# Score tiles of 64 by 64, earlier key projections, unread matmuls near the end, and another split of the last smoothings and roundings

## What was changed

- Scores: four copies of the queries, each with one head in four, so that one 64 x 64 matmul gives the scores of four heads (two per tile of queries in place of four). The copies are made in two halves of 512 positions.
- The key projections of entries 0 and 1 and the value projection of entry 0 stand ahead of the first linear attention, and the router's keys first of all; keys go to PSUM bank 1 in place of 2. The loads are put in another order.
- Unread matmuls (128 x 128 by 512, bf16), 33 in all, at seven places in TensorE's list near the end.
- Smoothings: both of entry 3 on GpSimd, the first of entry 2 on VectorE. Both roundings of entry 3 on ScalarE in place of VectorE. Entry 3's first result half is added on GpSimd. The output scale is a ScalarE operation.
- The lists of all engines are reordered around this, and the program is built with a smaller DMA scratch (2048).

```diff
+QUAD = 4
+WARM = 5
+SCRATCH = 2048
-        q_exp0 = sb("q_exp0", [P, NT, 2 * HD])
+        q_exp0 = sb("q_exp0", [P, NT, QUAD * HD])
+        v_bank = [1, 2, 2, 2]
+        QUADS = [slice(i * QUAD * HD, (i + 1) * QUAD * HD) for i in range(HEADS // QUAD)]
...
@@ sync: order of the loads
-            load_ctx(1); load_x(0); load_ctx(0); router; const; load_ctxT(0); gates; load_ctxT(1); load_x(1)
-            load_xT(0); aw; bw; const_bf; load_xT(1); load_x(3); load_ctxT(2); load_x(2); ...
+            router; const; load_ctx(0); load_ctx(1); load_x(0); load_ctxT(0); gates; load_ctxT(1); load_x(1)
+            aw; load_xT(0); load_x(2); load_xT(1); const_bf; bw; load_x(3); load_ctx(3); load_xT(2); ...
...
@@ scalar
-            def copy_q(b):
+            def copy_q(b, part):
                 act.wait_ge(q_mm, b + 1)
...
-                for u in range(2):
-                    A.activation(q_exp[b][:, :, u * HD:(u + 1) * HD], wide(ps_bc[b], 0).rearrange("p (i t) -> p i t", t=HD),
-                                 ACT.Identity, bias=q_bias[:, u:u + 1], scale=q_scale[:, u:u + 1]).then_inc(q_done, 1)
+                n = NT // 2
+                queries = ps_bc[b][:, part, :].rearrange("p (i t) -> p i t", t=HD)
+                for u in range(QUAD):
+                    A.activation(q_exp[b][:, part * n:(part + 1) * n, u * HD:(u + 1) * HD], queries, ACT.Identity,
+                                 bias=q_bias[:, u:u + 1], scale=q_scale[:, u:u + 1]).then_inc(q_done, 1)
+            def output_scale(c):
+                A.activation(qo[h][:, :], qs[h][:, 2:3], ACT.Copy, scale=tg[:, 3:4]).then_inc(qo_done[h], 1)
...
+            round_numbers(3, 0)
+            copy_whole(3, 0)
             tanh_gate(2)
-            copy_whole(3, 0)
+            round_numbers(3, 1)
             copy_whole(3, 1)
...
@@ tensor
             def project_k(a):
                 pe.wait_ge(ctx_loaded[a], 16)
-                pe.wait_ge(o0_done, a + 1)
-                halves(ps_a[a], 2, wk, ctx_in[a % 2][:, :], k_mm)
+                if a < 2:
+                    pe.wait_ge(const_in, 16)
+                else:
+                    pe.wait_ge(v_done, a)
+                    pe.wait_ge(sum_done[2], a)
+                if a == 1:
+                    pe.wait_ge(gk_done, 1)
+                halves(ps_a[a], 1, wk, ctx_in[a % 2][:, :], k_mm)
...
@@ scores
-                    for c in PAIRS:
+                    for c in QUADS:
                         mm = nc.tensor.matmul(ps[c, i * 2 * HD:(i + 1) * 2 * HD], q_exp[b][c, t, :],
                                               k_pad[b % 2][c, t * HD:(t + 2) * HD], start=False, stop=(i == TPB - 1))
...
+            def hold_clock(n):
+                pe.wait_ge(sum_done[3], 3)
+                for _ in range(WARM):
+                    nc.tensor.matmul(half_b[:, 0, :], ident_b, win, start=True, stop=True)
+            def hold_early(g):
+                pe.wait_ge(sub_done, GROUPS * 3 + g + 1)
+                for _ in range(WARM - 1):
+                    nc.tensor.matmul(half_a[:, g, :], ident_b, win, start=True, stop=True)
...
-            spread_max(0)
-            spread_max(1)
-            router_keys()
-            keys_values(0)
-            keys_values(1)
-            out0(0)
-            out0(1)
-            project_k(0)
-            project_k(1)
-            turn_x1(0)
-            rank_down(0, 0)
+            router_keys()
+            spread_max(0)
+            project_k(0)
+            project_k(1)
+            spread_max(1)
+            project_v(0)
+            keys_values(0)
+            out0(0)
+            keys_values(1)
+            out0(1)
+            rank_down(0, 0)
+            rank_down(0, 1)
+            turn_x1(0)
...
             attend(3, 0, FRONT)
             attend(2, 3, BACK)
             attend(3, 0, BACK)
+            hold_early(1)
+            hold_early(3)
             attend(3, 1, FRONT)
             project_o(2)
-            inner_down(1, 0)
             attend(3, 1, BACK)
             attend(3, 2, FRONT)
-            inner_down(1, 1)
             attend(3, 2, BACK)
+            hold_clock(0)
             attend(3, 3, FRONT)
             attend(3, 3, BACK)
+            hold_clock(1)
             project_o(3)
+            turn_whole(1, 2)
+            inner_down(1, 0)
+            inner_down(1, 1)
             turn_whole(2, 0)
+            hold_clock(2)
+            hold_clock(3)
             turn_whole(2, 1)
...
             turn_whole(2, 2)
+            hold_clock(4)
             inner_down(2, 0)
...
@@ gpsimd, end of the list
             rstd(3, 2)
-            scale_gate(2)
             scale_up(2)
             rstd(3, 3)
+            scale_gate(3)
             scale_up(3)
             add_result(1, 0)
             add_result(1, 1)
             add_result(2, 0)
             add_result(2, 1)
+            add_result(3, 0)
...
@@ vector, end of the list
+            scale_gate(2)
+            add_proj(3)
             find_scale(2, 0)
-            add_proj(3)
+            result(1, 0)
+            result(1, 1)
             find_scale(2, 1)
-            scale_gate(3)
             find_scale(3, 0)
             find_scale(3, 1)
             gate_values(2)
-            round_numbers(3, 0)
-            round_numbers(3, 1)
             up_values(2)
...
             result(3, 0)
-            add_result(3, 0)
             result(3, 1)
             add_result(3, 1)
```

More of the change, by code:

```diff
@@ L84, in gated_layers @@
         const = sb("const", [P, n_const])
-        wk, wv, wq, wo, kv_mask, ident_f, bias_in, even_odd, head_sel = (const[:, const_at[n]] for n, _ in PACKED)
+        wk, wv, wq, wo, kv_mask, ident_f, bias_in, quarters, even_odd, head_sel = (const[:, const_at[n]] for n, _ in PACKED)
         row_at, n_row = columns(ROWS)
@@ L107, in gated_layers @@
         magic = sb("magic", [P, 1])
-        q_exp0 = sb("q_exp0", [P, NT, 2 * HD])
-        v_exp0 = sb("v_exp0", [P, NT, 2 * HD])
+        q_exp0 = sb("q_exp0", [P, NT, QUAD * HD])
+        v_exp = [sb(f"v_exp{i}", [P, NT, 2 * HD]) for i in range(2)]
         probs0 = sb("probs0", [P, NT, 2 * HD])
@@ L181, in gated_layers @@
         second = [0, 0, 0, 1]
-        q_exp = [(q_exp0[:, :, :], tiles_in(agk, 0))[i] for i in second]
-        v_exp = [(v_exp0[:, :, :], tiles_in(agk, 1))[i] for i in second]
+        q_last = agk[:, :, :].rearrange("p a b -> p (a b)")[:, 0:NT * QUAD * HD].rearrange("p (t c) -> p t c", c=QUAD * HD)
+        q_exp = [(q_exp0[:, :, :], q_last)[i] for i in second]
+        v_exp = [v_exp[i][:, :, :] for i in second]
         probs = [(probs0[:, :, :], tiles_in(bw, 0))[i] for i in second]
@@ L316, in store @@
                 h, i = second[c], nth[c]
-                after(out_ready[h], 2 * i + n + 1)
+                if h and n:
+                    after(last_ready, 1)
+                else:
+                    after(out_ready[h], 2 * i + n + 1)
                 half = slice(n * HALF, (n + 1) * HALF)
                 sp.dma_start(out[c, :, half], rows_x[c][:, half]).then_inc(stored, 16)
+            load(flat(probs0[:, :, :])[0:ROUTER, 0:T + EXPERTS], router[:, :], router_in)
+            load(const[:, :], packed[:, :], const_in)
+            load_ctx(0)
             load_ctx(1)
             load_x(0)
-            load_ctx(0)
-            load(flat(probs0[:, :, :])[0:ROUTER, 0:T + EXPERTS], router[:, :], router_in)
-            load(const[:, :], packed[:, :], const_in)
             load_ctxT(0)
@@ L483, in _ @@
             rstd(3, 1)
+            clip(0)
+            smooth_inner(0)
             scale_gate(1)
+            rstd(2, 3)
+            weights(2, 0)
             scale_up(1)
-            weights(2, 0)
-            rstd(2, 3)
             weights(2, 1)
@@ L663, in _ @@
             spread(2, 0)
[L664 to L668, removed]
             mean(0, 2)
             spread(0, 2)
+            norm2(0)
+            copy_q(0, 0)
+            copy_q(0, 1)
+            keep_x2(1)
+            exp_scores(0, 0)
+            exp_scores(0, 1)
+            copy_v(1)
+            exp_q(2)
             exp_k(2)
-            copy_v(1)
+            copy_k(2)
+            keep_even(0, 0)
+            exp_scores(0, 2)
             mean(2, 1)
             spread(2, 1)
[L675 to L681, removed]
             exp_scores(0, 3)
-            keep_even(0, 0)
-            mean(1, 2)
-            spread(1, 2)
             keep_even(0, 1)
@@ L688, in _ @@
             keep_even(0, 3)
-            exp_routes(2)
+            norm2(1)
+            keep_x1(2)
+            mean(1, 2)
+            spread(1, 2)
             mean(3, 0)
             spread(3, 0)
[L692 to L696, removed]
+            copy_q(1, 0)
+            copy_q(1, 1)
+            exp_routes(2)
             mean(0, 3)
             spread(0, 3)
-            round_numbers(0, 0)
-            round_numbers(0, 1)
+            copy_zT(2)
             exp_scores(1, 0)
             exp_scores(1, 1)
+            exp_scores(1, 2)
+            norm3(0)
```

(183 more changed lines are left out.)

234 lines of the change are left out of this document (97 added, 137 removed).

## The computation

```python
x = x + tanh(g_xattn[0]) * linear_attention(layernorm(x), ctx)   # softmax over features / positions, 8 heads of 16
x = x + tanh(g_ffn[0])   * routed_experts(layernorm(x))          # 64 experts of rank 8, best 16, softmax gate
x = x + tanh(g_xattn[1]) * windowed_attention(layernorm(x), ctx) # below
x = x + tanh(g_ffn[1])   * int8_ffn(layernorm(x))                # below

def windowed_attention(x, cond):       # x, cond: 128 channels x 1024 positions; 8 heads of 16 channels
    q, k, v = Wq @ x + bq, Wk @ cond + bk, Wv @ cond + bv
    # position t sees the 16 keys t-8 .. t+7 (zeros outside)
    attn = softmax(einsum('hdt,hdtw->htw', q, windows(k)) * 16 ** -0.5)
    return Wo @ einsum('htw,hdtw->hdt', attn, windows(v)) + bo

def quant(x, inv):                     # per row
    xs = x * inv                       # "smoothing"
    s = max(abs(xs).max(-1) / 127, 1e-8)
    return round(xs / s), s            # "rounding"

def int8_ffn(x):                       # 128 rows of 1024; inner width 512
    gate, up = gemm(*quant(x, inv_gate), w_gate), gemm(*quant(x, inv_up), w_up)
    inter = clip(silu(gate) * up, -10, 10)
    return gemm(*quant(inter, inv_inter), w_down)
```

## The kernel as it stood

| what | value |
|---|---|
| time, median of 3 runs | 270.01 us (269.55 to 271.23) |
| profiled execution: time, span of its slowest core | 270.59 us, 268.8 us |
| spans of the 8 cores | 262.8 to 268.8 us |
| mean granted TensorE clock of the slowest core | 0.898 |
| TensorE busy, matmuls / weight loads | 214.4 us (80%) / 138.7 us (52%) |
| VectorE, ScalarE, GpSimd busy | 151.3, 110.9, 75.5 us (56%, 41%, 28%) |
| chain that ended last | PE 67%, DVE 13%, issue 10%, ACT 5%, DMA 3%, POOL 1% |
| of it, scores (L912) in half_b and half_a | 5% and 3% |
| of it, value products (L933) in half_b and half_a | 5% and 2% |

### Profiler output for the unedited kernel

How to read it: one execution, slowest core, us unless ns; L and a number is a source line. 1 busy time by engine, 2 the same in 40 slices (tenths; PEclk the granted TensorE clock), 3 DMA queues, 4 the chain that set the end, 5 groups by cost and what they waited for, 6 DMA issues and landing times.

```text
span 268.8 us, 10341 instructions; the slowest of 8 cores (262.8 to 268.8 us)
## 1 busy us (share of the span) xinstructions
PE 214.4 (80%) x4748; PEld 138.7 (52%) x4748; DVE 151.3 (56%) x292; ACT 110.9 (41%) x166; POOL 75.5 (28%) x104
## 2 busy tenths in 40 slices
PE   0199999899984996789999997799785569647852
PEld 0099577544573575235685864455554464514411
DVE  0673634314445357626689456962479563465995
ACT  1041335225960443278734384358501220536330
POOL 1000991101033050116305425012163040436203
PEclk9999999999997799599999999799976555975999
DMA  7999999992035002900000000000020000000204
GB/s 154 267 271 334 298 271 165 135 151 83 2 98 143 4 4 62 369 5 2 5 6 2 5 2 2 2 0 5 5 80 5 6 5 2 5 0 4 78 0 156
DMA packets 9307, 21.48 MB, mean 80 GB/s; under 512 B 672, under 2 KB 4896, under 8 KB 8624
## 3 DMA queue, kind: packets, MB, share of 16 engines
q1 hardware_dynamic: 8832, 17.68, 21.5%
q0 software_dynamic: 432, 3.15, 7.9%
HBM read 21.87 MB, written 2.10 MB: 89 GB/s over the span
## 4 chain that ended last, share of the span: by engine, by line
PE 67%; DVE 13%; issue 10%; ACT 5%; DMA 3%; POOL 1%; SPq 0%; DVEq 0%; ACTq 0%; POOLq 0%
PE half_a L863 8%; PE half_a L880 8%; PE half_b L782 7%; PE half_a L782 7%; PE half_b L912 5%; PE half_b L933 5%; PE half_b L863 3%; PE half_b L880 3%; PE half_a L912 3%; DMA rows_x<-in_x 3%; PE half_a L814 2%; PE half_b L962 2%; PE half_a L933 2%; PE half_a L826 2%; PE half_b L814 1%
## 5 line engine op out<-in xcount | busy, mean ns | idle before, releaser
L413 POOL TENSOR_TENSOR probs<-probs,p_rs 128x512 f32<-128x512 f32 x12 | 12.5, 1049 | 43.3 <-DVE p_rs L1328 43.3
L933 PE MATMUL half_b<-pT,v_exp 32*32 32x32 f32 x1536 | 19.4, 204 | 5.2 <-issue 3.6
L933 PEld LDWEIGHTS half_b<-pT,v_exp 32*32 32x32 f32 x1536 | 17.3, 115 | 10.5 <-issue 10.2
L912 PE MATMUL half_b<-k_pad,q_exp 32*32 32x32 f32 x1536 | 18.1, 197 | 5.5 <-issue 5.4
L393 POOL TENSOR_SCALAR ve<-ssq 128x1 f32<-128x1 f32 x14 | 2.7, 192 | 69.1 <-ACT passed L545 68.7
L912 PEld LDWEIGHTS half_b<-k_pad,q_exp 32*32 32x32 f32 x1536 | 15.7, 108 | 12.2 <-issue 12.1
L863 PE MATMUL half_a<-agk,norm_own 128*128 128x288 f32 x64 | 17.0, 411 | 0.0
L545 ACT ACTIVATE passed<-rows_x,nm 128x1024 f32<-128x1024 f32 x14 | 16.1, 1148 | 0.4
L880 PE MATMUL half_a<-bw,query_own 128*128 128x512 f32 x32 | 15.4, 626 | 0.0
L782 PE MATMUL half_a<-ctx_in,const 128*128 128x512 f32 x24 | 13.5, 692 | 0.7 <-ACT query_own L600 0.7
L863 PEld LDWEIGHTS half_a<-agk,norm_own 128*128 128x128 f32 x64 | 11.8, 190 | 3.7 <-issue 1.0
(11 more groups left out here) (231 smaller groups left out, 495.3 us busy)
## 6 DMA issues: line engine op xcount, KB each, us to landing
row_const<-in_rows SPq DMA_DIRECT2D x1, 2304.0 KB, 11.9
ctx_in<-in_ctx SPq DMA_DIRECT2D x4, 512.0 KB, 4.1
rows_x<-in_x SPq DMA_DIRECT2D x4, 512.0 KB, 15.2
agk<-in_AwT SPq DMA_DIRECT2D x1, 2048.0 KB, 14.5
bw<-in_BwT SPq DMA_DIRECT2D x1, 2048.0 KB, 20.4
out<-rows_x SPq DMA_DIRECT2D x8, 256.0 KB, 2.0
ctxT_own<-in_ctxT SPq DMA_DIRECT2D x3, 512.0 KB, 10.4
norm_own<-in_xT SPq DMA_DIRECT2D x3, 512.0 KB, 6.4
```

The source lines that it names most:

```text
L413: G.tensor_tensor(w, w, scale.unsqueeze(2).broadcast_to([P, TPB, 2 * HD]), ALU.mult).then_inc(w_done, 1)
L912: mm = nc.tensor.matmul(ps[c, i * 2 * HD:(i + 1) * 2 * HD], q_exp[b][c, t, :], k_pad[b % 2][c, t * HD:(t + 2) * HD], start=False, stop=(i ...
L933: mm = nc.tensor.matmul(ps[c, i * 2 * HD:(i + 1) * 2 * HD], v_exp[b][c, t, :], pT[b][c, t, :], start=True, stop=True)
```

## On the chip

The edit saved 8.1% of the run time.

The kernel took 249.12 us (median of 4 runs, 247.33 to 256.6) against 270.37 us before: a ratio of 0.919, 95% interval 0.911 to 0.927, 21 us less.

What follows compares the result with a forecast made beforehand. The prediction took TensorE to bound the kernel almost everywhere (busy 80% of the span, 67% of the chain of waits). Front, scores and end summed as 270 - 5 - 9 - 2 = 254 us, range 246 to 262.

Steps and rivals of the forecast that it cites:

- the front: Start of the kernel: router's keys first and key projections moved into TensorE's waits leave its unbroken stretch; 5 us off.
- the scores: Score matmuls: starts set the pace at 17.8 ns a record, so half as many take half as long; 9 us off.
- the end: Last part: smoothings on GpSimd, VectorE relieved, unread matmuls for the clock; 2 us off.
- clock term: TensorE between 210 and 220 us, granted 0.50 of its clock: unread matmuls may hold it up; within the end's 2 us.
- the next limit: Scores: ScalarE's query copies grow from 2 to 8 per batch and VectorE limits next, so 9 us taken, not 10.
- The final part: Last smoothings: two in a row on GpSimd lengthen the step by 2 to 3 us; VectorE sheds about 2.3 us.
- The rival: Unread matmuls stay on the path, 0.54 us each; score gain halves; about 273 us. Chance of slower by over 1%: 0.04.

## Afterwards

### Why the prediction was right, and why one step was wrong

The forecast was 254 us, between 246 and 262. Measured: 249.12 us. The sum was 5 us from the front, 9 us from the scores, 2 us from the end. The total held; the mechanism of its largest term did not. That the sum came near is in part luck: waits for instructions, which it took for the pace of the records, and a clock term that was far too small made up for TensorE time that grew where it was to shrink.

**The front (forecast 5 us): right in kind, 3.5 us in size.** The router's keys and the key projections were to leave an unbroken stretch of TensorE work, and did. The scores of entry 0 began at 66.0 us and not at 69.5 us. The chain of waits shows what held the rest: the weights of the experts landed only at 24.6 us, and GpSimd's seven column sums then ran until 36.7 us.

**The scores (forecast 9 us): the step that failed.** It said that 2048 records at 17.8 ns are paced by their starts and not by their columns, so that half as many take half as long, 18 us less of TensorE time. The records with 64 x 64 tiles took 31 ns each, and those with 32 x 32 tiles 9.5 ns where they ran without a break: a group of scores took 1.99 us (64 records) against 1.21 us (128 records). TensorE's busy time for the scores rose from 25.9 to 33.4 us. On the chain of waits the score lines rose from 8% of 268.8 us, 21 us, to 12% of 248.4 us, 30 us, while "issue" fell from 26 us to 13 us. The 17.8 ns had mixed two things, the records themselves and 10.5 us of waits put down to "issue". What the large tile takes away is these waits, and they come from elsewhere. VectorE did not become the next limit either: its share of the chain fell from 13% to 6%.

**The main cause.** The kernel became 21 us faster mainly because TensorE waits less for its own instructions: in the new lists the large tile is worth about 28 us, and the unread matmuls about 9 us more. TensorE's instructions arrive in blocks of 16.4 KB, 128 pairs of weight load and matmul, and in the traces of these kernels no two blocks came less than 3.2 us apart. The 32 x 32 score matmuls use up a block in 1.2 us, the 64 x 64 ones in 4.0 us. The kernel before hid part of this by putting wide matmuls between its small ones, and still paid. Its own timeline shows it (start us, us, engine, line, operation, records; in brackets the idle time before; L912 are the scores):

```profile
78.94 0.52 PE L912 MATMUL half_b<-k_pad,q_exp 32*32 32x32 f32 x36 [1.11 <-issue]
79.39 2.12 PE L826 MATMUL half_a<-kvs,query_own 128*128 128x136 f32 x16
81.35 0.38 PE L908 MATMUL half_b<-const_bf 128*128 128x512 bf16 x1
81.66 0.84 PE L912 MATMUL half_b<-k_pad,q_exp 32*32 32x32 f32 x74
86.18 0.96 PE L912 MATMUL half_b<-k_pad,q_exp 32*32 32x32 f32 x54 [3.68 <-issue]
```

36 + 16 + 1 + 74 = 127 records lie between a gap of 1.11 us and one of 3.68 us. The sum of such waits by core was 13.5 to 19.8 us before and 5.5 to 9.8 us after; those that are left stand for the most part at the value products, which are still 32 x 32. The new lists put four groups of scores in a row. With the small tiles put back into them (and two copies of the queries) the waits were 27.7 to 37 us, and the kernel took 1.024 of the time before in place of 0.919: the tile is worth about 28 us there. In the old lists the same tile made the kernel 3.0% slower (278.43 us), although the waits fell to 3.6 to 7.2 us: each group cost 0.8 us more, and 14.6 us of query copies then stood in the chain, against 1.1 us. And the new lists with small tiles (and four copies) and no unread matmuls took 284.59 us, 13 us more than before. Tile and lists gain only together: the tile ends most of the waits, and the lists hide most of its copies.

How firm is this? That the gaps are waits for instructions is shown by their spacing, one block or a whole number of blocks, and by when they end: on the eight cores of the kernel before, all 69 gaps of over 0.6 us (from 60 us on) ended 1.2 to 1.6 us after a packet of the instruction queue had landed. The 3.68 us gap above ended at 86.18 us; its packet moved from 83.9 to 84.8 us, and none had moved since 77.6 us. Small tiles spaced with wide matmuls fit: they waited 9.1 and not 24.1 us ahead of the scores. How the 28 us divide between the waits themselves and the clock that falls with them is open: behind such gaps four matmuls of a key projection took 3.71 us at a granted clock of 0.50, and 1.92 us at 1.00. Not shown is what the other order of the loads, the earlier value projection and the smaller DMA scratch are worth by themselves: no run had them alone. The Trainium skill, "Runtime: NRT & Kernel Launch", section "Instruction fetch mechanics", states that each engine's instructions are refilled in blocks of 16 KiB, 256 instructions, over a queue of their own. The traces agree: packets of 16.4 KB, about 256 instructions each. The Trainium skill calls the cost of crossing a block boundary there mostly hidden. Here single boundaries cost up to 6.5 us, and the measurement decides.

**The end (forecast 2 us): two sizes off.** The clock: I noted that it was granted at 0.50 between 210 and 220 us and gave the unread matmuls a small share. They are worth about 9 us (without them 257.59 us, ratio 0.954 against 0.919; the intervals leave 3 to 16 us). With them the clock stayed at 1.00 between 200 and 220 us on all cores, without them it was 0.64 to 0.91, and the wide matmuls there went at full pace: entry 3's output projection took 1.98 us and not 3.68 us. The final part: two smoothings in a row on GpSimd took 2.15 us each, 4.3 us, where one beside VectorE's had taken 3.19 us, so the step grew by 1.1 us and not by 2 to 3 us, and the chain no longer went through it. But from the end of the last output projection to the end the kernel took 33.9 us, 3.3 us more than before, in part because the last wide products ran at a reduced clock: the last gate and up products took 5.15 us at 0.68 (the same 16 matmuls took 3.63 us at 1.00 just ahead), and the eight of the last down product 3.38 us at 0.55, where they had taken 1.90 us before.

**The rival (273 us).** Its terms were unread matmuls that stay on the path at the low clock, and a score gain of half. The first failed since they ran at 0.24 us each and not at 0.54 us: the clock was already up when they came. The second was nearer than the forecast, and still too kind: in the scores' own TensorE time there was no gain at all.

### What to carry to other kernels

Count the instructions of a stretch of small matmuls as well as its columns: where an engine idles on nothing in the middle of a group, count the records between two such gaps. If it is always the same number or a multiple of it, and a packet of the instruction queue lands just before the engine goes on, it waits for its own program. Fewer, larger instructions and wide matmuls in between made these waits shorter here, and a large load issued at that moment made one of them 6.5 us long. Count records in the timeline and not in the chain, which can leave some out. A tile that looks neutral or harmful alone can be what makes another order of the work pay, so test it in the lists it is meant for.

### What the runs showed of the hardware

- Small fp32 matmuls on four 32 x 32 parts of the array followed each other at 9.5 ns a record, on two 64 x 64 parts at 31 ns: with half the instructions a group took 1.99 us and not 1.21 us.
- TensorE's instructions came in blocks of 128 weight loads and 128 matmuls, never less than 3.2 us apart, and TensorE went on 1.2 to 1.6 us after a block had landed.
- With 2.28 MB of row constants on the way, the next block of TensorE's instructions came 8.3 us after the one before, and TensorE idled for 6.5 us.
- An empty instruction that tests a semaphore already reached cost TensorE about 100 ns (2048 of them took the kernel from 249 to 446 us).
- A GpSimd product of 128 x 1024 took 2.15 us with VectorE idle or at work on other data, and 3.18 us, seen once, beside VectorE's own product of the same input.
